# Row maxima of an attention layer over 1,024 columns at once, with both TensorE products of a row tile in one slot

**Trace summary.** One profiled execution on the slowest core, in us unless ns is written; L12 is line 12 of the kernel. 1 busy time (PEld: TensorE's weight loads), 2 busy tenths in 40 slices (PEclk: granted clock), 3 DMA queues, 4 the chain that ended last, 5 costly groups with the idle time before them and its releaser, 6 DMA issues. The chain is left out here.

```text
span 2547.9 us, 44023 instructions
## 1 busy us (share of the span) xinstructions
PE 2217.5 (87%) x13454; PEld 1089.3 (43%) x13454; DVE 2001.0 (79%) x6179; ACT 1253.9 (49%) x1587; POOL 1528.6 (60%) x1534
## 2 busy tenths in 40 slices
PE   5864488989999898979999898989999998989898
PEld 2432363335533563326533563336532563336422
DVE  7886378888888889878888889888888778745663
ACT  6423133674357633674457633673357523572255
POOL 4777776757675777757675776757675776000000
PEclk9986689999999999999999999999999999999999
DMA  6684368546784467545784468545873458110100
GB/s 149 106 109 77 66 76 106 75 113 76 104 94 114 82 76 108 86 103 72 105 94 115 81 75 108 83 105 75 110 97 89 57 51 112 11 58 1 34 18 9
DMA packets 119831, 208.85 MB, mean 82 GB/s; under 512 B 40594, under 2 KB 66324, under 8 KB 119588
## 3 DMA queue, kind: packets, MB, share of 16 engines
q0 software_dynamic: 48800, 100.04, 39.0%
q1 hardware_dynamic: 60804, 71.56, 9.3%
q10 hardware_dynamic: 9984, 34.35, 4.2%
HBM read 171.84 MB, written 8.39 MB: 71 GB/s over the span
## 5 line engine op out<-in xcount | busy, mean ns | idle before, releaser
L500 POOL DMA_INDIRECT rows<-hscr,idx x1525 | 1527.4, 1002 | 642.7 <-issue 509.6
L1347 ACT ACTIVATE U<-ps 128x1024 f32<-128x1024 f32 x512 | 522.0, 1024 | 347.3 <-PE ps L1915 335.5
L924 DVE CUSTOM_DVE_ANT_0 junk<-ps,mb 128x512 bf16<-128x512 f32 x768 | 510.7, 691 | 126.9 <-PE ps L1889 120.4
L1913 PE MATMUL ps<-U 99*128 99x512 bf16 x1024 | 390.5, 381 | 11.7 <-ACT U L1333 7.0
L1915 PE MATMUL ps<-mT,identbig 128*128 128x512 fp8e4 x1024 | 389.1, 380 | 0.0
L1889 PE MATMUL ps<-U 96*128 96x512 bf16 x768 | 292.7, 381 | 20.6 <-DVE mxp L924 9.0
L1926 PE MATMUL ps<-U,vaug 128*17 128x512 f32 x2048 | 270.3, 600 | 37.9 <-ACT U L1347 37.2
L1793 PEld LDWEIGHTS ps<-haug,U 128*128 128x128 f32 x2048 | 271.2, 206 | 3.6
L1793 PE MATMUL ps<-haug,U 128*128 128x131 f32 x2048 | 272.7, 292 | 0.0
L1716 PE MATMUL ps<-identb,onesb 128*128 128x512 bf16 (+1 forms) x1176 | 267.7, 367 | 0.0
L837 DVE SCALAR_TENSOR_TENSOR U<-U,dcs,ps 128x1024 f32<-128x1024 f32 x128 | 163.3, 1277 | 93.6 <-PE ps L1835 84.6
(11 more groups left out here) (226 smaller groups left out, 3011.8 us busy)
## 6 DMA issues: line engine op xcount, KB each, us to landing
adjk<-in_adj SPq DMA_DIRECT2D x64, 512.0 KB
adjm<-in_adj ACTq DMA_DIRECT2D x64, 512.0 KB
rows<-hscr,idx POOLq DMA_INDIRECT x1525
U<-parts SPq DMA_DIRECT2D x744, 32.0 KB
x<-in_x SPq DMA_DIRECT2D x8, 512.0 KB, 4.9
hscr<-hA SPq DMA_DIRECT2D x8, 512.0 KB
out_x<-U SPq DMA_DIRECT2D x8, 512.0 KB
U<-ones SPq DMA_DIRECT2D x64, 6.0 KB
```

The costliest lines, as they stand in the source:

```text
L500: pool.indirect_dma_start(out=rows[:, t % 2, k * C:(k + 1) * C], out_offset=None, in_=hscr[par][:, :], in_offset=bass.IndirectOffsetOnAxis ...
L924: V.tensor_tensor_reduce(out=junk[:, n * HALF:(n + 1) * HALF], in0=ps[:, MXB + n, :], in1=mb[:, t, n * HALF:(n + 1) * HALF], scale=1.0, sc ...
L1347: A.activation(PT3[:, n % 2, 2 * m:2 * m + 2, :], ps[:, 2 * m:2 * m + 2, :], ACT.Exp).then_inc(p_ready.sem, 1)
L1913: M(o, stackk[0:KS, h, k * P:(k + 1) * P], stackq[0:KS, h, ih * HALF:(ih + 1) * HALF], start=True, stop=False)
```

**Old kernel.**

| | before |
|---|---|
| time, median of 3 runs | 2539.98 us |
| profiled execution, its own time | 2549.75 us |
| span of the profile | 2547.9 us |
| PE busy | 2217.5 us (87%) |
| DVE (VectorE) busy | 2001.0 us (79%) |
| ACT (ScalarE) busy | 1253.9 us (49%) |
| POOL busy | 1528.6 us (60%) |
| mean granted TensorE clock | 0.953 of full speed |

**Reference program.**

```python
def _L3_gnn_ref(x, adjacency, Wq, bq, Wk, bk, Wv, bv, Wo, bo):
    ...
    scores = jnp.einsum('bhnd,bhmd->bhnm', q, k) / math.sqrt(D)
    mask = adjacency[:, None, :, :] == 0
    scores = jnp.where(mask, -jnp.inf, scores)
    w = jax.nn.softmax(scores, axis=-1)
    out = jnp.einsum('bhnm,bhmd->bhnd', w, v)
```

**Patch.** The two products of a row tile go into banks 5 and 6 one behind the other, in one slot, and one reduction over 1,024 columns reads both. The 16 tiles of a group lie in 16 slots, `PAIR_SLOTS` = 0, 2, 4, 6, 9, 11, 13, 15, 18, 20, 22, 24, 27, 29, 31, 33. A pair waits for the reduction of the tile before it (`mx_used` at u); before, a product waited for the reduction of the half before the last. The counts of the two semaphores and the waits of ScalarE on them are changed to match.

```diff
--- before.py
+++ after.py
@@ -35,7 +35,7 @@
 GH = 2
 NG = H // GH
 MX0 = GH * T
-MXN = MX0 + (H - GH) * T * 2
+MXN = MX0 + (H - GH) * T
 EPS = 1e-5
 BIG = 2.0 ** 100
 HUGE = 3e38
@@ -55,6 +55,7 @@
 LOADS = 16
 FOLDS = 5
 PIECES = 2 * ROUNDS + 2
+PAIR_SLOTS = tuple(9 * i // 4 for i in range(GH * T))
 JW = P // WB
 CH_C = 1 + 6
 LN_STEPS = 4 + 3 * NEWTON + 1
@@ -917,18 +918,16 @@
                                 out=junk_first[:, v % 2, :], in0=banks(2 * (v % 2)), in1=mb[:, t, :], scale=1.0,
                                 scalar=-HUGE, op0=ALU.add, op1=ALU.max, accum_out=mxp[:, 0, hh, t:t + 1]).then_inc(mx_used.sem, 1)
                         else:
-                            for n in range(2):
-                                u = MX0 + (((grp - 1) * GH + hh) * T + t) * 2 + n
-                                dve.wait_ge(mx_full.sem, mx_full.of(g, u + 1))
-                                apart(dve)
-                                V.tensor_tensor_reduce(
-                                    out=junk[:, n * HALF:(n + 1) * HALF], in0=ps[:, MXB + n, :],
-                                    in1=mb[:, t, n * HALF:(n + 1) * HALF], scale=1.0, scalar=-HUGE, op0=ALU.add,
-                                    op1=ALU.max, accum_out=mxp[:, n, hh, t:t + 1]).then_inc(mx_used.sem, 1)
+                            u = MX0 + ((grp - 1) * GH + hh) * T + t
+                            dve.wait_ge(mx_full.sem, mx_full.of(g, u + 1))
+                            apart(dve)
+                            V.tensor_tensor_reduce(
+                                out=junk[:, :], in0=banks(MXB), in1=mb[:, t, :], scale=1.0, scalar=-HUGE, op0=ALU.add,
+                                op1=ALU.max, accum_out=mxp[:, 0, hh, t:t + 1]).then_inc(mx_used.sem, 1)
                 ch = Chain(ch_m, g, 4 * grp)
                 neg, r = mneg[:, 0, :, :], mneg[:, 1, :, :]
-                dve.wait_ge(mx_used.sem, mx_used.of(g, MX0 + grp * GH * T * 2))
-                V.tensor_tensor(neg, mxp[:, 0, :, :], mxp[:, 1 if grp else 0, :, :], ALU.max).then_inc(ch.sem, 1)
+                dve.wait_ge(mx_used.sem, mx_used.of(g, MX0 + grp * GH * T))
+                V.tensor_tensor(neg, mxp[:, 0, :, :], mxp[:, 0, :, :], ALU.max).then_inc(ch.sem, 1)
                 dve.wait_ge(ch.sem, ch.next())
                 V.tensor_scalar(m3[:, :, :, 0], neg, -1.0, None, ALU.mult).then_inc(ch.sem, 1)
                 dve.wait_ge(ch.sem, ch.next())
@@ -1232,7 +1231,7 @@
             def mask(g, t):
 
                 if not_first(g):
-                    act.wait_ge(mx_used.sem, mx_used.before(g, MXN - 2 * (T - 1 - t)))
+                    act.wait_ge(mx_used.sem, mx_used.before(g, MXN - (T - 1 - t)))
                 act.wait_ge(adjm_loaded[t % 2].sem, adjm_loaded[t % 2].of(g, 16 * (t // 2 + 1)))
                 if t == 0 and not_first(g):
                     act.wait_ge(mT_full.sem, mT_full.before(g, T))
@@ -1876,18 +1875,20 @@
 
             def next_scores(g, grp, v, beside_of):
 
-                h, t, n = grp * GH + v // (2 * T), v // 2 % T, v % 2
-                u = MX0 + (grp - 1) * GH * T * 2 + v
-                if v % (2 * T) == 0:
+                h, t = grp * GH + v // T, v % T
+                u = MX0 + (grp - 1) * GH * T + v
+                if v % T == 0:
                     pe.wait_ge(stacked[h].sem, stacked[h].of(g, STACK_DMAS * 16))
                 if v == 0:
                     pe.wait_ge(m3_ready.sem, m3_ready.of(g, h))
-                if u >= MX0 + 2:
-                    pe.wait_ge(mx_used.sem, mx_used.of(g, u - 1))
-                if u == MX0 + 1 and beside_of is not None:
+                if u >= MX0 + 1:
+                    pe.wait_ge(mx_used.sem, mx_used.of(g, u))
+                elif beside_of is not None:
                     pe.wait_ge(erow_ready.sem, erow_ready.of(beside_of, 1))
-                M(ps[:, MXB + n, :], stackq[0:KQ, h, t * P:(t + 1) * P], stackk[0:KQ, h, n * HALF:(n + 1) * HALF],
-                  start=True, stop=True).then_inc(mx_full.sem, 1)
+                for n in range(2):
+                    last = M(ps[:, MXB + n, :], stackq[0:KQ, h, t * P:(t + 1) * P], stackk[0:KQ, h, n * HALF:(n + 1) * HALF],
+                             start=True, stop=True)
+                last.then_inc(mx_full.sem, 1)
 
             def max_rows(g, grp):
                 if grp == 0:
@@ -2039,8 +2040,8 @@
                 keep_going(OUTB, 4)
 
                 def maxima(grp, slot):
-                    if slot < GH * T * 2:
-                        next_scores(g, grp + 1, slot, a)
+                    if slot in PAIR_SLOTS:
+                        next_scores(g, grp + 1, PAIR_SLOTS.index(slot), a)
                     if slot == 4:
                         beside(agg_T, 5 + grp, n, 4 + grp)
                     if slot == 12:
```

**Estimate beforehand.** The prediction took the TensorE-VectorE loop over one tile buffer to set the pace: 137 us for longer stretches plus 16 us behind lists, less 10 us of vanished waits, giving 2680 us, range 2635 to 2720.

**After the run.** Run time went up by 7.5%.

The kernel after takes 2729.27 us (median of 4 runs, 2726.58 to 2731.55) against 2539.53 us before: ratio 1.0746, 95% interval 1.0731 to 1.0761. It is 190 us slower. The profiled span grew by 180.8 us, from 2547.9 to 2728.7; the profiled execution of before, at 2549.75 us, was itself 10 us above the median.

What follows compares the result with a forecast made beforehand.

Steps and rivals of the forecast that it cites:

- VectorE's saving is 62 us of busy time, and the two engines are closely coupled: VectorE's maxima: one 1.22 us reduction replaces two of 0.69, 0.16 us over 384 tiles; TensorE mostly waits for VectorE.
- The 288.4 us of idle time: TensorE's idle time ahead of the weight loads of the maxima products, claimed to be mostly waiting for VectorE.
- The loop of 0.75 + 1.22 + 0.07 = 2.04 us: Between TensorE and VectorE: 0.75 from pair start to reduction start, 1.22 reduction, 0.07 until TensorE follows.
- The wide reduction takes away the second buffer: Banks of the maxima: both become one tile, so a pair must wait until the last tile is read whole.
- Twelve intervals at 2.04 and three at 2.30 plus 0.9, 32.3 us for slots 0 to 33: TensorE's stretch per group: twelve of fifteen intervals set by the loop, 0.9 for adjacency and aggregation; 26.6 us before.
- the growth was put at 137 us: TensorE's stretches from slot 0 to 33: 5.7 us more in each of 24 groups.
- 10 us off for waits that vanish: Waits on ScalarE and gathers, claimed to vanish in the longer stretches; 10 us taken off the loss.
- 2 us per graph behind the neighbour lists that VectorE builds after a group's last maxima, 16 us: Where lists and folds follow the maxima, the last reduction ends later, some 2 us per graph, 16 us.

**Why the prediction was wrong.**

The forecast was 2680 us with a range of 2635 to 2720; the kernel took 2729.3. The direction and the loop between the two engines held. The size was 50 us short: 10 us were taken off for waits that did not vanish, the growth of the stretches was put 14 us too low, and the last pair of each stretch, 11 us, was left out.

A stretch is here the time from slot 0 to 33 in which TensorE makes the products for the maxima of the next head group between the scores of the current one; there are 24. A plain stretch is one at a granted clock of 1.00 and without a long wait at its start.

**The main cause.** In these traces TensorE runs its products in the order of the program. In each stretch it stands in front of a pair of products until VectorE has read the last tile, with the scores of the current heads behind it. Pairs are 2.04 us apart where TensorE has only 1.32 or 1.86 us of its own work between them. TensorE's wait for these reductions rose from 9.0 to 128.6 us, and a plain stretch from 26.55 to 32.86 us, which is 151 of the 181 us by which the profile grew, if all 24 are counted as plain. Kernels that differ in one thing each divide the 190 us of the medians:

| kernel | us | step |
|---|---|---|
| before | 2540 | |
| pairs in every second slot, each product waits for its own bank, reductions of 512 | 2602.9 | +62 |
| the same pairs spread over slots 0 to 33 | 2624.5 | +22 |
| both products wait for the whole tile | 2693.6 | +69 |
| one reduction of 1,024 (the change) | 2729.3 | +36 |

The lost second buffer and the longer loop are the last two steps, 105 us; the first two, 84 us, come of the pairing and its slots. The shares hold for this order of steps. With the wide reduction already there, pairing the products is a gain: with one product to a slot that kernel took 3026.2 us.

**VectorE's saving is 62 us of busy time, and the two engines are closely coupled: both too large.** The saving measured 40.6 us in the reductions (510.7 to 470.1), as one of 1,024 columns shows 1.224 us against two of 0.691, and the 768 rows of before overlap a little. None of it reached the end time, because before the change VectorE hardly held TensorE up. The 288.4 us of idle time that the forecast read as TensorE's stand ahead of its weight loads, which run beside its products; the products themselves waited for these reductions only 9.0 us. In the timeline before, they follow one another without a gap, three products of 0.22 us from one of the maxima to the next:

```profile
1628.23 0.38 PE L1889 MATMUL ps<-U 96*128 96x512 bf16 x1
1628.45 0.38 PE L1913 MATMUL ps<-U 99*128 99x512 bf16 x1
1628.67 0.38 PE L1915 MATMUL ps<-mT,identbig 128*128 128x512 fp8e4 x1
1628.89 0.38 PE L1889 MATMUL ps<-U 96*128 96x512 bf16 x1
```

A kernel whose reductions read only one of the two banks, so that VectorE had 243 us less to do than before, still took 2604.1 us.

**The loop of 0.75 + 1.22 + 0.07 = 2.04 us: right.** The trace shows 2.04. With two reductions of 512 it is 1.90 us, with one of 512 1.51, and the plain stretch goes with it: 32.86, 31.4 and 27.9 us.

**The wide reduction takes away the second buffer: right, but not the whole story.** With the same instructions, only the wait on the whole tile put in the place of the wait on the own bank, the time went from 2624.5 to 2693.6 us. The forecast laid all of the loss on this and the longer loop. Yet two products back to back already cost 62 us with the own-bank wait: the second needs the bank that VectorE still reads and goes up to 0.6 us behind the first in place of 0.22, in front of the scores. Over the 384 pairs of that kernel the excess sums to 59 us.

**Twelve intervals at 2.04 and three at 2.30 plus 0.9, 32.3 us for slots 0 to 33: undersized.** It was eleven at 2.04 and 2.40, 2.41, 2.77, 2.84, 32.86 us: the four that the loop does not set took 10.4 us where the forecast had 9.8. Over 24 stretches the growth was put at 137 us and measured 151, as plain stretches.

**10 us off for waits that vanish: this step failed.** TensorE's wait for ScalarE's exponentials is 37.2 us before and after, and VectorE's for the gathers went from 41.9 only to 40.5. The wait of the sums' weight loads for ScalarE even rose, from 84.7 to 97.4 us. Nothing was given back there.

**Left out of the sum: the pair in slot 33 itself, also a failed step.** From slot 33 to the next slot 0 took 7.1 us before (8.85 less 1.74) and 7.55 after, about 0.44 us in each of 24 stretches, 11 us.

**2 us per graph behind the neighbour lists that VectorE builds after a group's last maxima, 16 us: right in size, with luck.** The stretches of the third head group, which the lists precede, sum to 279.4 us over the eight graphs and those of the fourth to 263.3; before, the two were equal. That is 16 us, but a part of it is time at a lowered clock, of which the forecast had nothing. The third head group took up to 36.1 us, with a wait of 2.67 us at its second pair. Behind that wait TensorE ran at half clock, as this timeline of the kernel after shows (starts of adjacent products 0.43 us apart, then 0.22):

```profile
1399.61 1.03 PE L1889 MATMUL ps<-U 96*128 96x512 bf16 x2 [2.67 <-DVE mxp L924]
1400.44 0.63 PE L1914 MATMUL ps<-U 99*128 99x512 bf16 x1
1400.87 0.63 PE L1916 MATMUL ps<-mT,identbig 128*128 128x512 fp8e4 x1
...
1406.76 0.39 PE L1914 MATMUL ps<-U 99*128 99x512 bf16 x1
1406.98 0.38 PE L1916 MATMUL ps<-mT,identbig 128*128 128x512 fp8e4 x1
```

All 24 stretches together grew by 173 us, from 635.7 to 809.0, which is 22 more than 151. This boundary is 16 of them. The other 6 are spread over all stretches, 14 of which ran at a mean clock below 1.00; how much the clock took there was not separated. With the list steps moved behind the last maxima this head group took 32.85 us in the same graph and the kernel 2718.2 us. The boundary is also where the spread of the pairs to slot 33 costs its 22 us: with the pairs in slots 0 to 30 and the own-bank wait, the third head group took no longer than the others.

Together the forecast had 143 us (137 and 16, less 10). The 10 that did not come back, the 14, the 11 and the 6 make it 184, against 181 in the profiles.

The Trainium skill, Perfetto Trace Analysis, "Optimizing Scalar/DVE Operations", has both sides of this case: larger operations help when the engine is saturated, and "If Scalar/Vector aren't saturated, but are causing bubbles on other engines, breaking up instructions may allow work to be completed sooner." The runs agree with the second: with the reduction broken in two and the same slots and wait as in the change, 2693.6 us in place of 2729.3.

**What to carry to other kernels.**

Before two small operations are joined, look at whether they were two buffers. If the joined one covers the whole buffer, producer and consumer take turns, and the price is the full loop (fill, hand over, read, hand back) less the work that the producer has in between, paid by everything behind it in its in-order queue. Read that loop from the spacing in the timeline, set it against the producer's own work per interval, and let the consumer's saved busy time count only where its queue, and not this loop, sets the pace. Keep the producer's operations apart as well: here two products back to back cost 62 us even with both buffers kept, as the second stood waiting in front of all other work.

**What was not expected of the hardware.**

Waits of about 0.6 us in each 2 us left TensorE's granted clock at 1.00 in many stretches, but not in all. Before, all 24 stretches ran at 1.00. After, 14 of them show a mean of 0.90 to 0.95, and where the wait had been 2.67 us the clock stood at 0.50 for the five microseconds from 1400 to 1405:

```profile
1395.00:1400.00 5.00, 1.79 (x7) 0.87 0.14 11
1400.00:1405.00 5.00, 5.00 (x14) 0.50 0.21 52
1405.00:1410.00 5.00, 4.44 (x23) 0.94 0.19 54
```

That is 1.2 in place of 2.4 GHz. The Trainium skill, TensorE: Matmul & The Clock Gate, Part 1, lists two states of the clock, idle at 1.2 GHz and busy at 2.4; this window of 0.50, behind the wait, agrees. With the list steps moved, so that this wait was gone, the same head group of the same graph ran at 1.00. What lowered the clock in stretches without such a wait was not shown. In the kernel with the wide reduction and one product per slot, where TensorE waits 312.7 us for VectorE, the mean granted clock over the span fell from 0.953 to 0.91, and groups with the same products of scores and maxima took 41.1 us at clock 1.00 and 48.0 us at 0.75. Waits that a sum counts once can so be paid a second time.
